# Attention and a tile-routed feed-forward in one launch: indirect DMAs written out, four base buffers, expert numbers for two tiles per load, two VectorE steps moved

## What was changed

GpSimd's gathers and scatters are written out for all 32 tiles instead of in a loop, take their index column straight from the token list without a copy of it, and four gathers are issued before the first scatter instead of three. ScalarE's base has four buffers instead of two and is made one tile ahead, behind the hidden activation. TensorE loads eight expert numbers at the end of every odd tile instead of four in the middle of each tile. VectorE does the key powers ahead of the first reduce of an odd pair, and both sign sums of a group at the end of the odd pair.

```diff
-        base = carve(1, 2 * L).rearrange("p (s n) -> p s n", s=2)
+        base = carve(1, 4 * L).rearrange("p (s n) -> p s n", s=4)
...
 # VectorE, attention
                     pr, ahead = Pair(i, k), Pair(i, k + 1)
+                    if pr.p == 1:
+                        k_powers(pr.g + 2, i + 1)
                     reduce_scores(ahead, 1, 0)
                     if pr.p == 0:
                         stats2_sums(dve, pr.g - 2, pr.par)
                     else:
-                        k_powers(pr.g + 2, i + 1)
                         k_high(pr.g + 2, pr.par)
                     reduce_scores(ahead, 1, 1)
                     split_maxima(ahead)
...
                     if pr.p == 0:
                         x_moments(pr.g + 2)
                         k_max(pr.g + 2, pr.par, i + 1)
-                    else:
-                        sum_signs(Pair(i, k - 1))
                     reduce_scores(Pair(i, k + 2), 0, 1)
                     if pr.p == 0:
                         invert(dve, pr.g - 1)
+                    else:
                         sum_signs(Pair(i, k - 1))
+                        sum_signs(pr)
...
-            sum_signs(Pair(B - 1, 3))
...
 # TensorE, expert tiles
                         down(Tile(i, k - 2), b)
-                        if b == 1 and Tile(i, k + 1).exists:
-                            load_experts(pe, pe_regs, Tile(i, k + 1))
+                    if k % 2 == 1 and Tile(i, k + 1).exists:
+                        load_two(Tile(i, k + 1))
+
+            def load_two(tile):
+
+                pe.load(pe_regs[tile.slot] + pe_regs[tile.slot + 1],
+                        expert_of[0:1, bass.ds(TB * tile.n, 2 * TB)])
...
 # ScalarE, expert tiles
-                wait(act, res_ready, t - 1)
-                act.activation(base[:, par], rows[:, tile.slot, 0:L], ACT.Identity,
+                wait(act, res_ready, t - 3)
+                act.activation(base[:, tile.slot], rows[:, tile.slot, 0:L], ACT.Identity,
...
                     split_high(Tile(i, k + 1))
-                    residual(Tile(i, k - 1))
                     hidden_high(Tile(i, k))
+                    residual(Tile(i, k + 1))
...
 # GpSimd, expert tiles
-            def gather(tile):
...
-                settle(pool)
-                pool.tensor_copy(gidx[:, k:k + 1], token_of[:, bass.ds(t, 1)]).then_inc(gidx_ready, 1)
-                wait(pool, gidx_ready, t + 1)
-                settle(pool)
+            def gather(t):
...
                 pool.indirect_dma_start(
-                    rows[:, k], None, ytab.rearrange("g p n -> (g p) n"),
-                    bass.IndirectOffsetOnAxis(ap=gidx[:, k:k + 1], axis=0),
-                    bounds_check=TOKENS - 1, oob_is_err=False).then_inc(gathered[k], 16)
+                    rows[:, t % 4], None, ytab.rearrange("g p n -> (g p) n"),
+                    bass.IndirectOffsetOnAxis(ap=token_of[:, t:t + 1], axis=0),
+                    bounds_check=TOKENS - 1, oob_is_err=False).then_inc(gathered[t % 4], 16)
...
-            for k in range(3):
-                gather(Tile(0, k))
-            passes(pool, body_slots, TILES // 4, first=2, last=1)
...
+            for t in range(4):
+                gather(t)
+            for t in range(TILES + 2):
+                gather(t + 4)
+                finish(t - 2)
```

More of the change, by code:

```diff
@@ L182, in build @@
         expert_of = carve(1, BLOCKS).bitcast(I32)
-        gidx = carve(1, 4).bitcast(I32)
-        sidx = carve(1, 4).bitcast(I32)
         xhl = carve(1, 2 * L).bitcast(F16).rearrange("p (s h c n) -> p s h c n", s=2, h=2, c=KC)
@@ L291, in build @@
         clean = sem("clean")
-        gidx_ready = sem("gidx_ready")
-        sidx_ready = sem("sidx_ready")
         gathered = [sem(f"gathered{k}") for k in range(4)]
@@ L1219, in body_slots @@
                         down(Tile(i, k - 2), b)
-                        if b == 1 and Tile(i, k + 1).exists:
-                            load_experts(pe, pe_regs, Tile(i, k + 1))
+                    if k % 2 == 1 and Tile(i, k + 1).exists:
[3 more added lines that the diff above has]
+                        expert_of[0:1, bass.ds(TB * tile.n, 2 * TB)])
             pe.wait_ge(expert_ready, 1)
-            load_experts(pe, pe_regs, Tile(0, 0))
+            load_two(Tile(0, 0))
             turn_slots(Tile(0, 0))
@@ L1289, in residual @@
                     return
-                t, par = tile.n, tile.par
+                t = tile.n
                 wait(act, gathered[tile.slot], 16 * tile.slot_turn + 16)
-                wait(act, res_ready, t - 1)
-                act.activation(base[:, par], rows[:, tile.slot, 0:L], ACT.Identity,
+                wait(act, res_ready, t - 3)
+                act.activation(base[:, tile.slot], rows[:, tile.slot, 0:L], ACT.Identity,
                                bias=rows[:, tile.slot, L + 1:L + 2], scale=rows[:, tile.slot, L:L + 1])\
@@ L1299, in body_slots @@
                     split_high(Tile(i, k + 1))
-                    residual(Tile(i, k - 1))
                     hidden_high(Tile(i, k))
+                    residual(Tile(i, k + 1))
             act.wait_ge(clean, 2)
             split_high(Tile(0, 0))
+            residual(Tile(0, 0))
             passes(act, body_slots, TILES // 4)
-            residual(Tile(TILES // 4 - 1, 3))
         @block.vector
@@ L1508, in scaled @@
                 wait(dve, base_ready, t + 1)
-                dve.tensor_tensor(res[:, tile.slot], res[:, tile.slot], base[:, par], ALU.add)\
+                dve.tensor_tensor(res[:, tile.slot], res[:, tile.slot], base[:, tile.slot], ALU.add)\
                     .then_inc(res_ready, 1)
@@ L1537, in _, with finish @@
             pool.wait_ge(y_out, 16 * GROUPS)
-            def gather(tile):
-                if not tile.exists:
+            def gather(t):
+                if t >= TILES:
                     return
-                t, k = tile.n, tile.slot
                 wait(pool, slot_t, t - 3)
                 wait(pool, base_ready, t - 3)
-                settle(pool)
-                pool.tensor_copy(gidx[:, k:k + 1], token_of[:, bass.ds(t, 1)]).then_inc(gidx_ready, 1)
-                wait(pool, gidx_ready, t + 1)
-                settle(pool)
                 pool.indirect_dma_start(
-                    rows[:, k], None, ytab.rearrange("g p n -> (g p) n"),
-                    bass.IndirectOffsetOnAxis(ap=gidx[:, k:k + 1], axis=0),
-                    bounds_check=TOKENS - 1, oob_is_err=False).then_inc(gathered[k], 16)
-            def finish(tile):
-                if not tile.exists:
-                    return
[L1558 to L1562, removed]
+                    rows[:, t % 4], None, ytab.rearrange("g p n -> (g p) n"),
+                    bass.IndirectOffsetOnAxis(ap=token_of[:, t:t + 1], axis=0),
+                    bounds_check=TOKENS - 1, oob_is_err=False).then_inc(gathered[t % 4], 16)
+            def finish(t):
+                if t < 0:
+                    return
                 wait(pool, res_ready, t + 1)
-                settle(pool)
                 pool.indirect_dma_start(
[L1566 to L1573, removed]
+                    out, bass.IndirectOffsetOnAxis(ap=token_of[:, t:t + 1], axis=0),
+                    res[:, t % 4], None, bounds_check=TOKENS - 1, oob_is_err=False)\
+                    .then_inc(scattered[t % 4], 16)
             pool.wait_ge(slot_high, 1)
@@ L1579, in _ @@
             pool.wait_ge(list_ready, 1)
-            for k in range(3):
-                gather(Tile(0, k))
-            passes(pool, body_slots, TILES // 4, first=2, last=1)
-            finish(Tile(TILES // 4 - 1, 2))
-            finish(Tile(TILES // 4 - 1, 3))
+            for t in range(4):
[3 more added lines that the diff above has]
+                finish(t - 2)
             for k in range(4):
```

## The program it belongs to

```python
# x, ctx: (8, 256, 512); 256 heads of 32 channels over the whole batch
x = x + attention(layernorm(x), ctx, ctx, klen)     # per (b, head): softmax(s_b * q^T k), 512 queries x 512 keys
xf = layernorm(x).reshape(2048, 512)
xn = rmsnorm(xf) * norm_weight
tile_sig    = sign(sum_h sign(up_w))                # 64 experts x 512
cluster_sig = sign(mean of 8 experts' tile_sig)     # 8 clusters
expert[n]   = best expert inside the best cluster   # argmax of xn @ signatures
h   = relu(sign(up_w[expert]) @ xn * up_scale[expert])          # 128 hidden
y   = sign(down_w[expert]) @ h * down_scale[expert] * output_scale[expert]
out = x + xf + y
```

## Where the time went without the edit

| | |
|---|---|
| time, 3 runs | 612.91 us (611.26 to 615.94) |
| profiled execution: time, span | 615.88 us, 614.1 us |
| mean granted clock of TensorE | 0.915 |
| TensorE matmuls busy | 463.8 us (76%) |
| VectorE busy | 441.5 us (72%) |
| ScalarE busy | 330.1 us (54%) |
| GpSimd busy | 259.8 us (42%) |
| expert tiles, 495 to 598 us: TensorE, VectorE busy | 86.21 us, 76.20 us of 103 |

### One profiled run, no edit

How to read it: one execution, slowest core, us unless ns; L and a number is a source line. 1 busy time by engine, 2 the same in 40 slices (tenths; PEclk the granted TensorE clock), 3 DMA queues, 4 the chain that set the end, 5 groups by cost and what they waited for, 6 DMA issues and landing times. The chain is left out here.

```text
span 614.1 us, 11057 instructions
## 1 busy us (share of the span) xinstructions
PE 463.8 (76%) x2327; PEld 205.5 (33%) x2328; DVE 441.5 (72%) x972; ACT 330.1 (54%) x469; POOL 259.8 (42%) x446
## 2 busy tenths in 40 slices
PE   0288778888787888878878897589348688888882
PEld 0023223232232222322322222278235344444540
DVE  4567598788678877867868867498836567777772
ACT  0057557576575665756746767345435445445440
POOL 8202235444443453562462534124133465555542
PEclk9999799899898998989979898759857899999997
DMA  4733696687587488588567553468652444443221
GB/s 143 148 109 116 156 209 148 189 197 172 175 209 189 143 211 192 149 191 206 149 177 197 135 151 121 155 205 264 208 157 70 131 146 145 132 138 86 77 60 30
DMA packets 56285, 94.98 MB, mean 155 GB/s; under 512 B 14112, under 2 KB 26720, under 8 KB 56260
## 3 DMA queue, kind: packets, MB, share of 16 engines
q1 hardware_dynamic: 41924, 52.70, 34.1%
q10 hardware_dynamic: 9216, 33.56, 18.7%
q0 software_dynamic: 5120, 8.44, 4.7%
HBM read 75.53 MB, written 12.87 MB: 144 GB/s over the span
## 5 line engine op out<-in xcount | busy, mean ns | idle before, releaser
L797 DVE TENSOR_REDUCE mx<-sq_ps 128x1 f32<-128x512 f32 x256 | 164.0, 683 | 66.1 <-PE sq_ps L557 64.2
L679 ACT ACTIVATE arena<-st_ps,expscale 128x1024 f32<-128x1024 f32 x128 | 139.8, 1111 | 20.9 <-PE st_ps L591 19.7
L612 PE MATMUL pv_ps<-arena 128*64 128x512 f32 x512 | 137.8, 662 | 0.5 <-ACT arena L679 0.5
L557 PE MATMUL sq_ps<-arena 96*128 96x512 f16 x256 | 91.1, 413 | 42.2 <-DMA arena<-arena 24.2
L591 PE MATMUL st_ps<-arena 100*128 100x512 f16 x256 | 84.0, 413 | 15.9 <-ACT arena L671 14.6
L671 ACT ACTIVATE arena<-mt_ps 4x1024 f16<-4x1024 f32 x32 | 32.5, 1016 | 106.5 <-PE mt_ps L577 106.5
L1196 PE MATMUL sq_ps<-w_dn,arena 128*128 x256 | 78.5, 394 | 1.0 <-DVE arena L1495 0.2
L612 PEld LDWEIGHTS pv_ps<-arena 128*64 128x64 f32 x512 | 47.1, 203 | 62.6 <-issue 56.8
L1184 PE MATMUL st_ps<-arena,w_up 128*128 128x64 f16 x512 | 49.1, 201 | 20.8 <-issue 20.2
L1184 PEld LDWEIGHTS st_ps<-arena,w_up 128*128 x512 | 40.5, 100 | 55.5 <-issue 37.3
L557 PEld LDWEIGHTS sq_ps<-arena 96*128 96x128 f16 x256 | 20.2, 99 | 115.1 <-DVE mx L797 68.5
(11 more groups left out here) (153 smaller groups left out, 614.6 us busy)
## 6 DMA issues: line engine op xcount, KB each, us to landing
arena<-in_up_h ACTq DMA_DIRECT2D x32, 512.0 KB, 3.4
arena<-in_dn_h ACTq DMA_DIRECT2D x32, 512.0 KB, 4.9
arena<-arena SPq DMA_DIRECT2D x96, 128.0 KB, 6.0
arena<-in_x SPq DMA_DIRECT2D x32, 256.0 KB, 6.6
arena<-sctab SPq DMA_DIRECT2D x128, 64.0 KB
ytab<-arena SPq DMA_DIRECT2D x16, 258.0 KB, 7.1
arena<-in_ctx_k SPq DMA_DIRECT2D x16, 256.0 KB, 9.1
arena<-in_ctx_v SPq DMA_DIRECT2D x16, 256.0 KB, 7.2
```

Source lines behind the costliest of these rows:

```text
L557: pe.matmul(sq_ps[:, t, :], qst[0:96, pr.par, pr.p, e, q:q + P], kst[0:96, pr.par, pr.p, e, :], start=True, stop=True).then_inc(sq_done, 1)
L612: mm = pe.matmul(pv_ps[64 * e:64 * e + 64, :], values_and_ones(pr, e, 2 * half + c), pt[:, 2 * half + e, c, :], start=(half == 0 and c == ...
L679: act.activation(pt[:, 2 * half + e], st_ps[:, 2 * e:2 * e + 2, :], ACT.Exp, scale=expscale[:, bass.ds(GH * pr.g + pr.j(e), 1)]).then_inc( ...
L797: dve.tensor_reduce(mx[:, pr.slot, e, c:c + 1], sq_ps[:, t, :], AX.X, ALU.max, negate=True).then_inc(max_done, 1)
```

## Forecast, written ahead of the run

Three bounds in three stretches, two acted on: TensorE and VectorE feeding each other in attention, a nearly always busy TensorE in the expert stretch. 612.9 - 7 - 4 - 3.3 = 598.6; forecast 599 us, 8 in 10 between 586 and 609.

## Timing with the edit

Faster: a run takes 0.59% less time than it did.

The changed kernel takes 612.45 us (median of 20 runs, 608.03 to 621.66); the kernel before, run beside it, 615.33 us (median of 20 runs, 610.45 to 620.71). The ratio is 0.9941 (95% interval 0.9918 to 0.9964): 0.6% faster, 3.6 us by the ratio, where 2.3% was forecast. So a profile is read for where TensorE waits, and times are compared by medians and ratios.

A forecast was written before the change was run, and what follows sets the result against it.

The forecast's parts named there:

- the attention's 7 us: Attention stretch: maxima come up to 1.2 us earlier, saving half of TensorE's 14.2 us wait on VectorE, 7 us.
- the register load's 4 us: Expert stretch: one load for two tiles halves 26 waits totalling 18.3 us; between 9 us and none saved, 4 counted.
- the late gather's 3.3 us: Expert stretch: the one late gather's 3.3 us wait goes, as GpSimd runs further ahead and row buffers free earlier.
- The two sign sums put together: Attention: sums moved behind the second half of the maxima, into VectorE's 1.18 us of slack, cost about nothing.
- The strongest contrary case: Expert-stretch loads paid by number stall TensorE 2.1 us each, 11 us more; sums eat attention's gain: 621 us (slower: 0.07).

## Looking back

### Why the prediction was wrong

The forecast was 599 us; the kernel takes 612.45 us, 0.6% less than the kernel before. The main cause of so small a gain: in the attention TensorE's time went from one wait to others, and the register load is paid by the number of values, so one load of eight in place of two of four saved nothing. In the attention the 12.5 us that TensorE no longer waited for VectorE's split maxima came back as 8.5 us more for the reduces, which stand behind two sign sums put together, and 6.8 us more for the transfers of the key and query stacks; with lighter transfers the same moves were worth 6.7 us. Of the three savings in the sum, the attention's 7 us and the register load's 4 us did not come, and the third, the late gather's 3.3 us, is near what was measured. The sum also started from 612.9 us, a median of three runs; twenty runs gave 615.33 us, which is 2.4 us of the miss.

- **The attention, 7 us forecast: the step that failed is that half of TensorE's wait for VectorE's split maxima would shorten the attention.** The wait did go, from 14.2 us in the kernel before to 1.3 us in the changed one. Two kernels that differ in VectorE's moves alone (the key powers ahead of the first reduce of an odd pair, both sign sums behind its last) show what became of it: 614.96 us without the moves, 615.75 us with them, while that wait falls from 14.0 to 1.5 us. A group of heads cannot start before its key and query stacks have come by DMA; TensorE reached the next group's scores earlier and waited 25.3 us for the stacks instead of 18.5 us, and it waited 18.1 us for the reduces of the maxima instead of 9.6 us. The stacks' transfers share nearly full DMA engines (0.92 busy in the group looked at) with the expert weights, which hold a third of the time there. With three quarters of the weight transfers left out the moves took the kernel from 589.24 to 582.53 us, 6.7 us. So the moves paid where the transfers left room, and not where they did not; the granted clock was higher there too (0.99 for 0.95), and no run separates the two. That 6.7 lies so near the forecast's 7 is luck: of 13.5 us less waiting for the split maxima there, 9.3 us came back at the reduces, which the forecast put at nothing. The profile before had the warning: 15.5 us of TensorE's waits in the attention were already put down to the stacks' DMAs, more than the 14.2 us that the forecast counted on.
- **The two sign sums put together, forecast to cost about nothing: a second step that failed.** The forecast set 1.18 us of VectorE's slack against them. Together they take 2.33 us, the reduce behind them then starts with no idle time in front of it, and TensorE waits mostly 0.48 us for it, 15 times in the attention and 8.4 us in all; that is nearly the whole rise of its wait for the reduces, 8.5 us with full weight transfers and 9.3 us with lighter ones. No run moved the key powers and left the sums where they were, so whether TensorE would have waited elsewhere instead, for the stacks above all, stays open.
- **The register load, 4 us forecast as a middle between 9 and 0: no gain was measured.** A load of eight numbers takes 1944 ns, one of four 1002 ns, one of a single number 303 ns, so the time goes by the number, about 235 ns each, and a halved count of loads saves only some 60 ns a pair. At the tile boundary TensorE then stood for up to 2.5 us once in two tiles instead of some 0.7 us twice. With the old load put back into the changed kernel it took 615.75 us, ratio 0.9972 (0.9934 to 1.001) against 0.9941 (0.9918 to 0.9964), a tile 4.40 us against 4.46 us: no difference that can be told. The strongest contrary case, 2.1 us of stop for each load at the boundary and 11 us lost, had the price of the load right and the stop too long on average: from 460 us to the end there are 22.5 us in 14 stops, 1.6 us each, and with the old load 21.3 us in 30 stops. That the load is the stop, and not the wait for VectorE behind it, is shown by loading one number for two tiles: the stretch from the token list to the end became 14.6 us shorter and the kernel took 597.46 us. TensorE's clock was granted in full there (1.00 from 500 to 560 us, 0.91 in the changed kernel), so part of that gain can be the clock's.

  The Trainium skill (Runtime: NRT & Kernel Launch, section Instruction fetch mechanics) puts a TENSOR_LOAD at about 200 ns for each register, also when many are loaded at once. The traces agree in kind, with 235 ns measured here for each value loaded from SBUF. By that figure, as an estimate, one load of eight costs as much as two of four, and the load's term would have been nought.
- **The late gather, 3.3 us forecast.** It is gone from the trace. The written-out gathers and scatters with the four base buffers alone gave 614.96 us, ratio 0.9959 (0.9926 to 0.9993), 2.5 us by the ratio. By the medians most of the measured 0.6% can so be put down to this part, but that it is the late gather is not shown. The stop for it is not of one size in each execution: the stretch from the token list to the end took 168.5 us in the profile before, 165.2 to 165.9 us in three other kernels with the old gathers, and 165.2 to 165.9 us in three with the new ones. So the size of this term may have come out near by luck.

The range, 586 to 609 us, was too narrow. The attention's term took a wait that the trace names and did not ask for what TensorE would wait next; the register load's term was a middle between two prices, and the price by the number, which makes it nought, was the true one.

### What to carry to other kernels

A wait that goes away is a gain only up to the next bound, so before counting it look at what the same engine waits for right behind it: here the reduces behind two sums that had been moved, and the group's own transfers on DMA engines that were 0.92 busy, took all of it back, and some of it was kept when the transfers were made smaller. Work that is moved into slack is to be held against that slack with its whole length: 2.33 us of sums did not fit. Register loads on TensorE's queue are to be counted by values, not by instructions: neither place hid much of them here (about 0.7 of 1.0 us showed in the middle of a tile, about 1.6 of 1.9 us at its end), and loading fewer values did gain.

### What was not expected of the hardware

- The weight transfers cost far more than the wait for them shows. They come in behind the attention's work, and leaving out three quarters of them took 26.8 us off the kernel before (616.04 to 589.24 us), while TensorE's wait for the stacks fell only from 15.5 us to 2.3 us. The granted clock of TensorE over 30 to 360 us rose from 0.95 to 0.99 with it. Why the clock rose no run tells.
- In the tiles the granted clock was 1.00 (500 to 560 us) in the kernels where TensorE stood some 0.7 us in each tile, and 0.91 in the changed kernel, where it stood up to 2.5 us once in two tiles; the mean of a down matmul there rose from 384 to 418 ns. The clock has two levels, 1.2 and 2.4 GHz, and 0.91 is a mean over both. With one number loaded for two tiles it was 1.00 again. In the changed kernel's timeline (start us, us, engine, line) four transposes behind a stop of 2.01 us take 1.08 us, and those of the next tile, with no stop ahead of them, 0.60 us:

```profile
549.36 1.08 PE L1171 MATMUL st_ps<-ident,arena 128*128 128x128 f32 x4 [2.01 <-issue]
...
553.67 0.60 PE L1171 MATMUL st_ps<-ident,arena 128*128 128x128 f32 x4
```

  Over the two stretches that these lines open the granted clock was 0.61 (549.30 to 553.70 us) and 1.00 (553.70 to 558.30 us). Stops of 2.54, 2.00 and 1.89 us were followed by 0.62 to 0.63 in the same way, though one of 2.50 us was followed by 1.00. So a long stop can cost more than its length, and no run tells which ones do.
